# A four-block network: first attention's scores taken batch by batch in four row groups, fifth transpose and second attention's jobs in another order

## The chip, the core and the metric

One core of one Trainium2 chip runs the whole network in one program. The metric is device microseconds; the kernel before took 2283.46 us (median of 3 runs, 2281.19 to 2284.2).

## What is computed

64 sequences of 128 tokens of width 128 pass four blocks, each added to its input. Both attentions take their keys and values from a context of 77 rows per sequence; all is float32.

```python
def _L0_xattn_ref(q, k, v, Wq, Wk, Wv, Wo, bo):   # 16 heads of 8
    attn = softmax(einsum('bnhc,bmhc->bhnm', qh, kh) * SCALE)
    return einsum('bhnm,bmhc->bnhc', attn, vh).reshape(B, QL, DIM) @ Wo.T + bo
def _L1_xattn_ref(q, k, v, mask, Wq, Wk, Wv, Wo, bo):   # 16 heads of 64
    dots = where(mask, -max, einsum('bhid,bhjd->bhij', qh, kh) * scale)
    return einsum('bhij,bhjd->bhid', softmax(dots), vh) @ Wo + bo
x = x + _L0_xattn_ref(_layernorm(x), ctx_1024, ctx_1024, ...)
x = x + _L0_ffn_ref(_layernorm(x), ...)     # eight dense experts, GELU, gated
x = x + _L1_xattn_ref(_layernorm(x), ctx_1024, ctx_1024, mask, ...)
x = x + _L1_ffn_ref(_layernorm(x), ...)     # the best two of eight experts, SwiGLU
```

## The kernel before

The blocks run one after the other: `first_attention`, `dense_experts`, `fused_attention` (the second attention, with the routing of the last block worked in), `routed_experts`. Each engine has its own hand-written program; semaphores join them. A float32 product is made of three passes over parts hi and lo of both operands (`passes`, lines 60 to 62).

**First attention.** A *batch* is one sequence. It is worked as two *units* of 8 heads; unit `n` is half `u = n % 2` of batch `n // 2`. Eight units (four batches) make a *group*, 16 groups in all. Every engine walks over *slots* `n`, and the group's other work (context transposes `ct`, keys `k`, values `v`, queries `xt` and `q`, output `ot`, `y`, and for the next block `nt`, `lg`: the *fronts*) is laid into slots by a table: within a group slot 0 has ct, 1 k, 2 nt and v, 3 lg and ot, 4 xt, 5 q, 6 y, and 7 none. In slot `n` TensorE does, in this order: four transposes of unit `n-1`'s probabilities (line 641); the scores of unit `n+1` (lines 60 to 62, tile `S`); the values product of unit `n-2` (line 658; five chunks, which the trace records as ten matmuls); the fifth transpose of unit `n-1` (line 646); the slot's fronts. `kbd` holds a group's keys block-diagonally: row `8*head + c`, and for each of the 8 heads of a unit its own 77 columns. A unit's scores take the 64 rows of its heads and 616 columns, in two matmuls of 308 columns per pass, one PSUM bank each: six matmuls. `S` has four banks, two per unit, so that the scores of unit `n` wait for VectorE's subtraction of unit `n-2` (`sub_done`).

The four transposes and the fifth share the PSUM tile `PT`. ScalarE copies the four (line 373), then TensorE may make the fifth, ScalarE copies that (line 375), and then the next unit's four may begin. In slot `n` ScalarE does: the exponential of unit `n` (line 367), copy 373 and copy 375 of unit `n-1`, then its part of the slot's fronts (cast 362, 354, 352, copy 346). VectorE does the softmax's maximum and subtraction of unit `n+1` (lines 476, 480), the lower parts of the fronts, layer statistics, and the normalisation of a finished batch. SyncE spreads keys and values into `kbd` and `VB` with DMAs of a few rows each (lines 252, 261).

**Second attention.** Again 128 units in 16 groups; a *half* is four units (8 heads of four batches). Keys and values of a half are made one half ahead by *jobs*: eight `k` (a head's keys, three passes of 308 columns; ScalarE and VectorE write the parts of `K`), six `v` (`v, t, q`: rows `t` of the values of four heads, three passes of 512 columns; ScalarE copies them to `VR`). `jobs_of(half, i)` says which are in the half's `i`-th slot. In slot `n` TensorE does the scores of unit `n+1` (first the mask, line 1459), the four transposes of `n-1`, two jobs, the fifth transpose, the other jobs, and the values product of `n-1` (line 1490), whose last chunk waits for ScalarE's second copy. Before the first scores of a half TensorE waits for all eight of its `k`. SyncE sends the values through DRAM to lay their rows out anew (`flatten`, lines 913 to 924). For the routing, `rt` and `lg` of a finished group make its router logits; after a chunk of groups five steps a to e (VectorE) rank the tokens, and GpSimd sends every token's row to its place with an indirect DMA (`send`, line 977), two or three in a slot.

## Time and profile before

| | |
|---|---|
| median of 3 runs | 2283.46 us |
| profiled execution: own time, span | 2290.36 us, 2288.6 us |
| TensorE busy, weight loads busy | 1984.9 us (87%), 1651.7 us (72%) |
| VectorE, ScalarE, GpSimd busy | 71%, 46%, 31% of the span |
| mean granted clock of TensorE | 0.947 |

The times of the rows below are microseconds from the start of the span. PEld is TensorE's loading of weights, which runs beside its matmuls; each matmul has a load of its own, so the starts of the loads show the order and the pace of the engine. Matmuls are pipelined and their recorded ends are modelled, so that one starts before the one ahead has ended.

### The profile page before, as it was taken

To read this page: it belongs to the slowest core of one execution; us is meant where nothing else is said; L and a number is where in the kernel's file an instruction comes from. 1 tells how busy PE (TensorE), PEld (TensorE's weight loads), DVE (VectorE), ACT (ScalarE), POOL (GpSimd) and SP (SyncE) were. 2 spreads that over 40 slices of the span, in tenths; PEclk is the share of its full clock that TensorE was granted. 3 is DMA by queue.
4 is the path that set the end of the run, shared out by engine and by line. 5 is a ranking of instruction groups with operands and counts; after the bars stand their busy time and mean duration, and the time that the engine had idled before them with its cause. 6 is when DMAs were issued, how large, how long until landed. Compare 5 with 4: busy or idle time off the path is not lost. (4 is left out here: it accounts for less than half of the span.)

```text
span 2288.6 us, 36173 instructions
## 1 busy us (share of the span) xinstructions
PE 1984.9 (87%) x11726; PEld 1651.7 (72%) x11726; DVE 1631.4 (71%) x3467; ACT 1059.8 (46%) x2067; POOL 719.4 (31%) x711
## 2 busy tenths in 40 slices
PE   5999999995898999967999899899998179999991
PEld 4888888884666777756888788788877157777770
DVE  4667777773887777745888888888888247777775
ACT  2444544442444444424555455455554046556550
POOL 3222222221332000001223364264265514444441
PEclk9989999997999999978999999999999589999995
DMA  2111111120994000023444354344444156666656
GB/s 45 29 28 29 32 32 32 31 53 2 393 398 168 0 0 0 0 46 102 123 125 123 111 143 124 113 134 135 119 130 114 33 174 213 218 200 208 210 187 220
DMA packets 349320, 261.83 MB, mean 114 GB/s; under 512 B 89494, under 2 KB 308890, under 8 KB 343969
## 3 DMA queue, kind: packets, MB, share of 16 engines
q1 hardware_dynamic: 322768, 206.87, 31.5%
q10 hardware_dynamic: 17296, 35.94, 4.1%
q0 software_dynamic: 9088, 16.94, 2.3%
q8 instruction: 87, 1.43, 0.3%
q14 instruction: 81, 0.66, 0.1%
HBM read 141.78 MB, written 111.83 MB: 111 GB/s over the span
## 5 line engine op out<-in xcount | busy, mean ns | idle before, releaser
L1993 ACT ACTIVATE E_G<-E_U,B 128x512 f32<-128x512 f32 x256 | 176.5, 689 | 232.0 <-PE E_U L62 230.1
L952 POOL TENSOR_TENSOR L_Pm<-L_Pm,L_inv 128x616 f32<-128x616 f32 x128 | 155.7, 1217 | 312.6 <-DVE L_inv L1176 311.9
L1674 POOL DMA_INDIRECT slots_out<-E_YS,E_XI x156 | 167.5, 1074 | 255.9 <-DVE E_YS L1707 218.0
L60 PE MATMUL E_Y<-E_GP,E_W 128*128 128x512 f32 x412 | 177.4, 431 | 47.0 <-DVE E_GP L1963 36.1
L1692 DVE SCALAR_TENSOR_TENSOR E_G<-E_U,E_BI,E_SL 128x512 f32<-128x512 f32 x156 | 117.1, 751 | 114.7 <-ACT E_SL L1742 92.9
L1963 DVE TENSOR_TENSOR E_GP<-E_G,E_GP 128x512 fp32r<-128x512 f32 x256 | 191.8, 749 | 8.8
L1062 ACT COPY L_PTs<-L_PT 128x512 f32<-128x512 f32 x128 | 75.2, 587 | 264.1 <-PE L_PT L1469 262.4
L1490 PE MATMUL L_Y<-L_VF,L_PTs 128*128 128x128 f32 (+1 forms) x1280 | 175.1, 280 | 20.2 <-ACT L_PTs L1067 20.1
L1490 PEld LDWEIGHTS L_Y<-L_VF,L_PTs 128*128 128x128 f32 (+1 forms) x1280 | 161.1, 192 | 37.7 <-ACT L_PTs L1067 25.9
L658 PE MATMUL L_O<-L_VB,L_PTs 128*128 128x72 f32 (+1 forms) x1280 | 177.5, 286 | 0.4 <-ACT L_PTs L375 0.4
L658 PEld LDWEIGHTS L_O<-L_VB,L_PTs 128*128 128x128 f32 (+1 forms) x1280 | 158.5, 197 | 23.8 <-issue 23.8
L1742 ACT ACTIVATE E_SL<-E_U,E_BI 128x512 f32<-128x512 f32 x156 | 107.5, 689 | 142.3 <-PE E_U L62 77.3
L62 PE MATMUL E_Y<-E_GP,E_W 128*128 128x512 f32 x412 | 165.1, 401 | 0.0
L61 PE MATMUL E_Y<-E_GP,E_W 128*128 128x512 f32 x412 | 164.6, 400 | 0.0
L60 PEld LDWEIGHTS E_Y<-E_GP,E_W 128*128 128x128 f32 x412 | 78.3, 190 | 113.7 <-DVE E_GP L1963 52.7
L1961 DVE CAST E_GP<-E_G 128x512 fp32r<-128x512 f32 x256 | 119.4, 466 | 55.2 <-ACT E_G L1993 54.4
L476 DVE TENSOR_REDUCE L_top<-L_S 128x8 f32<-128x616 f32 x128 | 102.2, 798 | 65.7 <-PE L_S L62 65.7
L977 POOL DMA_INDIRECT slots_in<-L_shared,L_POS x128 | 126.5, 988 | 44.0 <-issue 32.0
L1163 DVE TENSOR_REDUCE L_top<-L_S 128x8 f32<-128x616 f32 x128 | 101.8, 795 | 52.9 <-PE L_S L62 52.7
L60 PE MATMUL E_U<-E_XT,E_W 128*128 128x512 f32 x312 | 130.8, 419 | 3.1 <-DMA E_W<-weight_parts 2.8
L1056 ACT ACTIVATE L_Pm<-L_Pm 128x616 f32<-128x616 f32 x128 | 91.9, 718 | 83.9 <-DVE L_Pm L1167 83.9
L375 ACT COPY L_PTs<-L_PT 104x128 f32<-104x128 f32 x128 | 34.1, 266 | 199.9 <-PE L_PT L646 199.9
(253 smaller groups left out, 5772.7 us busy)
## 6 DMA issues: line engine op xcount, KB each, us to landing
E_W<-weight_parts SPq DMA_DIRECT2D x39, 1024.0 KB, 6.0
slots_in<-E_blank ACTq DMA_DIRECT2D x1, 35100.0 KB, 139.2
L_VF<-values_flat SPq DMA_DIRECT2D x128, 256.0 KB
E_W<-weight_parts SPq DMA_DIRECT2D x39, 512.0 KB, 6.9
values_flat<-L_VR SPq DMA_DIRECT2D x64, 308.0 KB
E_XI<-slots_in SPq DMA_DIRECT2D x39, 260.0 KB, 2.8
E_YI<-slots_out SPq DMA_DIRECT2D x16, 512.0 KB, 6.6
L_VF<-values_flat SPq DMA_DIRECT2D x128, 52.0 KB
```

The lines of the kernel that those rows point to most:

```text
L60: nc.tensor.matmul(out, left[0], right[0], start=start, stop=False)
L61: nc.tensor.matmul(out, left[0], right[1], start=False, stop=False)
L62: return nc.tensor.matmul(out, left[1], right[0], start=False, stop=stop)
L658: last = pe.matmul(O[:, u * HH * VW:(u + 1) * HH * VW], PTs[0:rows, n % 2, c, :], VB[0:rows, g % 2, j, c, :, u, :], start=c == 0, stop=c = ...
L952: nc.gpsimd.tensor_tensor(p, p, inv[:, n % PB].unsqueeze(2).to_broadcast([P, HH, KL]), ALU.mult).then_inc(p_done, 1)
L977: nc.gpsimd.indirect_dma_start(prep.XS, bass.IndirectOffsetOnAxis(ap=POS[:, k, g0 * GB + b:g0 * GB + b + 1], axis=0), XN[:, c % 2, b, k, : ...
L1490: last = pe.matmul(Y[:, j * P:(j + 1) * P], PTs[0:rows, n % 2, c, :], VF[0:rows, n % FB, c, :], start=False, stop=s == 1 and c == CH - 1, ...
L1674: nc.gpsimd.indirect_dma_start(prep.YD, bass.IndirectOffsetOnAxis(ap=XI[:, i % XB, j, P:P + 1].bitcast(U32), axis=0), YS[i % 2][:, j, :], ...
L1692: nc.vector.scalar_tensor_tensor(G[:, n % 2, :], U[:, n % 2, 1, :], BI[:, i % XB, NC + c:NC + c + 1], SL[:, n % 2, :], ALU.add, ALU.mult). ...
L1961: nc.vector.tensor_copy(GP[0][:, c % 4, :], G[:, c % 4, :]).then_inc(h_done, 1)
L1963: nc.vector.tensor_tensor(GP[1][:, c % 4, :], G[:, c % 4, :], GP[0][:, c % 4, :].bitcast(F32), ALU.subtract).then_inc(l_done, 1)
L1993: nc.scalar.activation(G[:, c % 4, :], U[:, c % 4, :], ACT.Gelu, bias=dense.B1[:, c:c + 1]).then_inc(g_done, 1)
```

## The change

In the first attention a batch's two units have their scores taken together, every second slot: the 128 rows of heads are taken as four groups of 32 rows (four heads, 308 columns each), each with a bank of `S` of its own, and the twelve matmuls go round the four groups three times, once per pass. `kbd` needs half the columns. The scores of batch `b` wait for the subtraction of both units of batch `b-1`. The values product is split: chunks 0 and 1, the fifth transpose, chunks 2 to 4.

In the second attention the jobs of a half are put 2k+2v, 3k+1v, 3k+1v, 2v (before: 2k+2v three times, then 2k); `rt` and `lg` come two slots later, and with them the routing steps and the sends; SyncE's `flatten` follows the values' new slots, and the context and the mask of a group are loaded some slots earlier.

```diff
@@ first_attention
-        kbd = [sb(f"kbd{i}", [P, 2, GB, HW], F32R) for i in range(2)]
+        kbd = [sb(f"kbd{i}", [P, 2, GB, 4 * KL], F32R) for i in range(2)]
...
-                        sp.dma_start(kbd[g % 2][rows, :, :, head % HH * KL:(head % HH + 1) * KL].bitcast(F32),
+                        sp.dma_start(kbd[g % 2][rows, :, :, head % 4 * KL:(head % 4 + 1) * KL].bitcast(F32),
...
-                def scores(n):
-                    g, j, u = n // 8, n // 2 % GB, n % 2
-                    if n % 8 == 0:
+                def scores(b):
+                    g, j = b // GB, b % GB
+                    if j == 0:
                         wait_released(pe, ("q", g))
                         pe.wait_ge(kbd_loaded[g % 2], 16 * NH * (g // 2 + 1))
-                    if n >= 2:
-                        pe.wait_ge(sub_done, n - 1)
-                    rows = slice(64 * u, 64 * u + 64)
-                    x = [x[rows, (g * GB + j) * P:(g * GB + j + 1) * P] for x in XT]
-                    for q in range(2):
-                        last = passes(nc, S[:, n % 2, q, 0:4 * KL], x,
-                                      [kbd[g % 2][rows, i, j, 4 * KL * q:4 * KL * (q + 1)] for i in range(2)])
-                    last.then_inc(s_full, 1)
+                    if b:
+                        pe.wait_ge(sub_done, 2 * b)
+                    for i, (x, k) in enumerate(((0, 0), (0, 1), (1, 0))):
+                        for u in range(2):
+                            for q in range(2):
+                                rows = slice(64 * u + 32 * q, 64 * u + 32 * q + 32)
+                                last = pe.matmul(S[:, u, q, 0:4 * KL], XT[x][rows, b * P:(b + 1) * P],
+                                                 kbd[g % 2][rows, k, j, :], start=i == 0, stop=i == 2)
+                            if i == 2:
+                                last.then_inc(s_full, 1)
 
                 def transposes(n):
                     pe.wait_ge(exp_done, n + 1)
...
-                def values(n):
+                def values(n, chunks):
                     g, j, u = n // 8, n // 2 % GB, n % 2
                     if n % 8 == 0:
                         pe.wait_ge(vb_loaded[g % 2], 16 * len(PIECES) * (g // 2 + 1))
                     if n >= 2:
                         pe.wait_ge(norm_done, n // 2)
                     pe.wait_ge(pt_done, 2 * n + 2)
-                    for c in range(CH):
+                    for c in chunks:
                         rows = P if c < CH - 1 else LASTROWS
                         last = pe.matmul(O[:, u * HH * VW:(u + 1) * HH * VW], PTs[0:rows, n % 2, c, :],
                                          VB[0:rows, g % 2, j, c, :, u, :], start=c == 0, stop=c == CH - 1)
-                    last.then_inc(val_done, 1)
+                    if CH - 1 in chunks:
+                        last.then_inc(val_done, 1)
 
                 for key in fronts[-1]:
                     front(key)
...
                 for n in range(SLOTS):
                     if 1 <= n <= NU:
                         transposes(n - 1)
-                    if n + 1 < NU:
-                        scores(n + 1)
+                    if n + 1 < NU and n % 2:
+                        scores((n + 1) // 2)
                     if 2 <= n <= NU + 1:
-                        values(n - 2)
+                        values(n - 2, (0, 1))
                     if 1 <= n <= NU:
                         last_transpose(n - 1)
+                    if 2 <= n <= NU + 1:
+                        values(n - 2, (2, 3, 4))
                     for key in fronts.get(n, ()):
                         front(key)
 
@@ fused_attention
-        if i == 3:
-            return [("k", half, 6), ("k", half, 7)]
-        return [("k", half, 2 * i), ("v", half, i, 0), ("k", half, 2 * i + 1), ("v", half, i, 1)]
+        if i == 0:
+            return [("k", half, 0), ("v", half, 0, 0), ("k", half, 1), ("v", half, 0, 1)]
+        if i == 1:
+            return [("k", half, 2), ("v", half, 1, 0), ("k", half, 3), ("k", half, 4)]
+        if i == 2:
+            return [("k", half, 5), ("v", half, 1, 1), ("k", half, 6), ("k", half, 7)]
+        return [("v", half, 2, 0), ("v", half, 2, 1)]
...
     for g in range(NG - 1):
-        schedule(8 * g + 12, ("rt", g))
-        schedule(8 * g + 13, ("lg", g))
+        schedule(8 * g + 14, ("rt", g))
+        schedule(8 * g + 15, ("lg", g))
     for c, (g0, groups) in enumerate(CHUNKS[:-1]):
-        at = 8 * (g0 + groups) + 6
+        at = 8 * (g0 + groups) + 8
         for i, part in enumerate("abc"):
             routing[at + i] = (part, c)
         schedule(at + 3, ("cnt", c))
...
+                inputs(1)
                 for n in range(NU):
-                    if n % 8 == 0 and n // 8 + 1 < NG:
-                        inputs(n // 8 + 1)
-                    half, t = (n + 1) // 4 + 1, (n + 1) % 4
-                    if half < 2 * NG and t < 3:
-                        flatten(half, t)
+                    if n % 8 == 3 and n // 8 + 2 < NG:
+                        inputs(n // 8 + 2)
+                    half, i = (n + 1) // 4 + 1, (n + 1) % 4
+                    if half < 2 * NG and i != 1:
+                        flatten(half, max(i - 1, 0))
 
             @block.gpsimd
             def _(pool):
```

TensorE in the first attention, slots 6 and 7 of a group, before (L_S are the scores, L_O the values product, L641 and L646 the transposes):

```order
L641 MATMUL L_PT<-ident,L_Pm 128x128 x4
L60 MATMUL L_S<-L_kbd,XT 128x308
L61 MATMUL L_S<-L_kbd,XT 128x308
L62 MATMUL L_S<-L_kbd,XT 128x308
L60 MATMUL L_S<-L_kbd,XT 128x308
L61 MATMUL L_S<-L_kbd,XT 128x308
L62 MATMUL L_S<-L_kbd,XT 128x308
L658 MATMUL L_O<-L_VB,L_PTs 128x72 x5
L646 MATMUL L_PT<-ident,L_Pm 104x128
L604 MATMUL L_R<-L_bo_bf,L_three 128x512
L609 MATMUL L_R<-L_W,XT 128x128 x12
L641 MATMUL L_PT<-ident,L_Pm 128x128 x4
```

and now (the engine has moved two lines down in the file):

```order
L643 MATMUL L_PT<-ident,L_Pm 128x128 x4
L660 MATMUL L_O<-L_VB,L_PTs 128x72 x2
L648 MATMUL L_PT<-ident,L_Pm 104x128
L660 MATMUL L_O<-L_VB,L_PTs 128x72 x3
L604 MATMUL L_R<-L_bo_bf,L_three 128x512
L609 MATMUL L_R<-L_W,XT 128x128 x12
L643 MATMUL L_PT<-ident,L_Pm 128x128 x4
L633 MATMUL L_S<-L_kbd,XT 128x308 x12
L660 MATMUL L_O<-L_VB,L_PTs 128x72 x2
L648 MATMUL L_PT<-ident,L_Pm 104x128
L660 MATMUL L_O<-L_VB,L_PTs 128x72 x3
```

Slot 6 has no scores any more, slot 7 those of both units; the fifth transpose stands between the second and third chunk of the values.

VectorE in the second attention, the slot with `i` = 3 that also carries xt and ct (L1163 and L1167 are the softmax; L1156 the lower part of a `k`), before:

```order
L1163 TENSOR_REDUCE L_top<-L_S 128x8
L1167 TENSOR_TENSOR L_Pm<-L_S,L_top 128x616
L1156 TENSOR_TENSOR L_K<-L_R,L_K 128x4x77
L1173 TENSOR_REDUCE L_den<-L_Pm 128x8
L1176 RECIPROCAL L_inv<-L_den 128x8
L1156 TENSOR_TENSOR L_K<-L_R,L_K 128x4x77
L1147 TENSOR_TENSOR L_xT<-L_R,L_xT 128x512
L1151 TENSOR_TENSOR L_cT<-L_R,L_cT 128x308
L1216 TENSOR_SCALAR L_ve<-MV 128x4
```

and now, from the end of the slot ahead:

```order
L1166 TENSOR_TENSOR L_K<-L_R,L_K 128x4x77 x2
L1125 TENSOR_SCALAR L_xn<-X,L_mv,L_rstd 128x128 x4
L1173 TENSOR_REDUCE L_top<-L_S 128x8
L1177 TENSOR_TENSOR L_Pm<-L_S,L_top 128x616
L1183 TENSOR_REDUCE L_den<-L_Pm 128x8
L1186 RECIPROCAL L_inv<-L_den 128x8
L1157 TENSOR_TENSOR L_xT<-L_R,L_xT 128x512
L1161 TENSOR_TENSOR L_cT<-L_R,L_cT 128x308
L1226 TENSOR_SCALAR L_ve<-MV 128x4
```

The half's last two `k` stood in this slot, the second behind the sums (L1173); now they stand at the end of the slot ahead.

GpSimd at the end of the second attention (L952 is the last unit's weighting, L957 the root that the last group's layer norm needs), before:

```order
L977 DMA slots_in<-L_shared,L_POS 69120x130 x2
L952 TENSOR_TENSOR L_Pm<-L_Pm,L_inv 128x616
L977 DMA slots_in<-L_shared,L_POS 69120x130 x10
L957 TENSOR_TENSOR L_rstd<-L_ve,minus_half 128x4
L966 COPY L_shared<-L_shared 128x4x128
```

and now:

```order
L987 DMA slots_in<-L_shared,L_POS 69120x130
L962 TENSOR_TENSOR L_Pm<-L_Pm,L_inv 128x616
L987 DMA slots_in<-L_shared,L_POS 69120x130 x14
L967 TENSOR_TENSOR L_rstd<-L_ve,minus_half 128x4
L976 COPY L_shared<-L_shared 128x4x128
```

Fourteen sends stand between the last weighting and the root where ten did.

## Rows read from the trace of the kernel before

**Rows 1.** Busy time of each engine in two stretches of the first attention; PEclk is the granted clock.

```profile
core 0: us, PE busy (x) PEld busy (x) DVE busy (x) ACT busy (x) POOL busy (x), PEclk, DMA share, GB/s
120.00:130.00 10.00, 10.00 (x43) 8.79 (x43) 4.71 (x13) 2.84 (x7) 4.15 (x5) 0.53 0.19 21
...
200.00:350.00 150.00, 147.18 (x1116) 128.93 (x1116) 110.29 (x257) 73.90 (x153) 47.06 (x52) 1.00 0.18 30
```

**Rows 2.** First attention, TensorE's weight loads in time: start, us, engine, line, tile, [idle before].

```profile
286.92 0.42 PEld L641 LDWEIGHTS L_PT<-ident,L_Pm 128*128 128x128 f32 x4
...
313.15 0.48 PEld L641 LDWEIGHTS L_PT<-ident,L_Pm 128*128 128x128 f32 x4 [0.16 <-issue]
...
315.90 0.17 PEld L646 LDWEIGHTS L_PT<-ident,L_Pm 128*104 128x104 f32 x1
...
317.59 0.42 PEld L641 LDWEIGHTS L_PT<-ident,L_Pm 128*128 128x128 f32 x4
318.18 0.18 PEld L60 LDWEIGHTS L_S<-L_kbd,XT 64*128 64x128 f32 x1 [0.17 <-issue]
318.29 0.19 PEld L61 LDWEIGHTS L_S<-L_kbd,XT 64*128 64x128 f32 x1
318.43 0.19 PEld L62 LDWEIGHTS L_S<-L_kbd,XT 64*128 64x128 f32 x1
...
319.22 1.19 PEld L658 LDWEIGHTS L_O<-L_VB,L_PTs 128*128 128x128 f32 x10 [0.18 <-issue]
320.29 0.17 PEld L646 LDWEIGHTS L_PT<-ident,L_Pm 128*104 128x104 f32 x1
321.09 0.42 PEld L641 LDWEIGHTS L_PT<-ident,L_Pm 128*128 128x128 f32 x4 [0.63 <-issue]
...
324.57 0.42 PEld L641 LDWEIGHTS L_PT<-ident,L_Pm 128*128 128x128 f32 x4 [0.30 <-issue]
```

**Rows 3.** First attention, ScalarE's work in order of time.

```profile
313.47 0.59 ACT L362 CAST XT<-L_R 128x512 fp32r<-128x512 f32 x1 [0.44 <-PE L_R L62]
...
314.57 0.58 ACT L373 COPY L_PTs<-L_PT 128x512 f32<-128x512 f32 x1
...
321.84 0.59 ACT L373 COPY L_PTs<-L_PT 128x512 f32<-128x512 f32 x1
```

**Rows 4.** First attention, weight loads of the value projection, 77 columns each.

```profile
301.04 0.15 PEld L62 LDWEIGHTS L_R<-L_W,XT 128*77 128x77 f32 x1
301.11 0.15 PEld L60 LDWEIGHTS L_R<-L_W,XT 128*77 128x77 f32 x1
```

**Rows 5.** Second attention, 1100 to 1740 us, TensorE's waits: us in total, times, longest.

```profile
PE L_S L1459 <- DVE L_K L1156: 20.6, 24, 1.0
PE L_Y L1490 <- ACT L_PTs L1067: 16.5, 22, 2.4
```

**Rows 6.** Second attention, TensorE's matmuls in order of time.

```profile
1408.66 0.49 PE L1490 MATMUL L_Y<-L_VF,L_PTs 104*128 104x128 f32 x2 [0.23 <-ACT L_PTs L1067]
1410.11 0.29 PE L1459 MATMUL L_S<-L_mb,ident_bf 128*128 128x308 bf16 x1 [0.97 <-DVE L_K L1156]
...
1411.59 0.39 PE L60 MATMUL L_R<-L_cT,L_A 128*128 128x308 f32 x1
...
1412.10 0.39 PE L60 MATMUL L_R<-L_VW,L_cT 128*128 128x512 f32 x1
...
1412.80 0.27 PE L1474 MATMUL L_PT<-ident,L_Pm 128*104 128x128 f32 x1
```

**Rows 7.** End of the second attention, GpSimd's and VectorE's work in order of time.

```profile
1778.33 1.01 POOL L977 DMA_INDIRECT slots_in<-L_shared,L_POS  x1 [0.16 <-issue]
...
1789.74 0.95 POOL L977 DMA_INDIRECT slots_in<-L_shared,L_POS  x1 [0.30 <-issue]
...
1791.80 0.35 DVE L1211 TENSOR_SCALAR L_shared<-X,MV,L_rstd 128x128 f32<-128x128 f32 x1 [8.97 <-POOL L_rstd L957]
```

**Rows 8.** Second attention, SyncE's DMA issues in order of time, one half.

```profile
1415.34 0.89 SPq L913 DMA_DIRECT2D values_flat<-L_VR  x2
...
1436.84 0.75 SPq L913 DMA_DIRECT2D values_flat<-L_VR  x2
```

## Prediction

> **What bounds the kernel now.** I first read the busy time by stretches, then each attention's order of time, then the waits. The change touches two of the four blocks, the first attention (about 30 to 535 us) and the second (about 1060 to 1780 us); the others keep their code. In the first attention TensorE is busy 147.2 of 150 us and VectorE 110.3 [rows 1]: the clock is full, and TensorE's order sets the pace. A group of eight slots lasts 317.59 - 286.92 = 30.67 us [rows 2]. The slot that starts at 317.59 reads off the weight loads [rows 2]: transposes and the gap behind them 0.59; the scores, from their first load to the values' first load, 1.04; values 1.07 for ten loads; the fifth transpose at 2.70. Then 0.80 until the next transposes, 0.63 of it idle: ScalarE must copy the fifth transpose first. That slot has no front; the next one (to 324.57) has only ct and takes 3.48, the same. A long front covers that chain: slot 6 with y takes 317.59 - 313.15 = 4.44. In the second attention TensorE waits 20.6 us for VectorE's `K` ahead of a half's scores and 16.5 us for ScalarE's copy ahead of the last value chunk, in 640 us [rows 5]. Both fall in the slots with `i` = 3, which have only two `k`: after the last value chunk the scores start 0.97 late [rows 6].
>
> **First attention, part by part.** The scores' count stays: twelve matmuls a batch. Their stretch X, from first load to the values' first load, is the unknown, since no row shows two row groups side by side. By the rows for one unit [rows 2], the first load takes 0.11, each further matmul 0.14, and 0.23 lie behind the last start. Twelve in single file: 0.11 + 11 x 0.14 + 0.23 = 1.88. Four at once, three rounds: 0.11 + 2 x 0.14 + 0.23 = 0.62. If only the loads stay in single file, at the 0.11 of a 128-column load: 11 x 0.11 + 0.23 = 1.44. The fastest pace at which any row shows load and matmul pairs issued is 0.07 [rows 4]: 11 x 0.07 + 0.23 = 1.00. I take 1.00: four groups on different rows and banks have nothing to share but the issue, and of the four values this is the one that a row shows as an issue pace. An upper end beyond single file is a gap of 0.18, as now stands between scores and values [rows 2], at each of the eleven changes of row group: 1.88 + 11 x 0.18 = 3.86.
>
> On this point the Trainium skill has two rules. "TensorE: Matmul & The Clock Gate", section on LDWEIGHTS, says that a load of 32 rows costs as much as one of 128, since the columns count; taken alone it makes X 1.44, against this change. The same page, in its part on packing small matmuls, says that loads overlap with running matmuls where the row group differs, and has 3.07 times the pace for four groups; an estimate by that is 3 x 4 x 0.14 / 3.07 + 0.34 = 0.89. No run here shows either yet.
>
> A slot's end then follows from when the fifth transpose can start. In a slot with scores TensorE is ready at 0.59 + X + 4 x 0.107 = 1.02 + X, without at about 0.42 + 0.43 = 0.85. But ScalarE's copy must be done: it ends 1.34 after the slot's start where no cast comes ahead (321.84 + 0.59 - 321.09), and 2.00 where the slot ahead had a front with a cast (cast at 313.47, copy ends at 315.15) [rows 3]. Behind the fifth transpose (0.11) now stand six value matmuls (0.64), so that the next transposes start 0.80 later at the earliest, as now, or after 0.75 and the front.
> - Slot 7: 1.02 + 1.00 = 2.02, + 0.80 = 2.82 for 3.50: -0.68.
> - Slot 0: 1.34 + 0.1 = 1.44, + 0.75 and ct's 0.33 (idle 0.30 with it, 0.63 without [rows 2]) = 2.52 for 3.48: -1.0.
> - Slot 6: 2.00 + 0.1, + 0.75, and y as before (1.57) = 4.42 for 4.44: nothing. The scores are gone, but ScalarE's cast, exponential and copy take their place: the fifth transpose moves only from 2.75 to 2.10, and the values moved behind it use that up.
> - Slots 1 to 5 are of slot 6's kind, or have scores beside such a chain (2.02 against 2.0): about -0.1 each, an estimate, -0.55 in all.
>
> That is -2.25 a group. VectorE needs 110.3 / 150 x 30.67 = 22.6 us a group [rows 1], 5.6 for two mean slots, more than the 5.3 that slots 7 and 0 then last, and now it also waits for each batch's scores behind its second subtraction; elsewhere it has statistics or a lower part to do meanwhile. I give back 0.3: **-1.95 a group**. With 15.3 groups (the first runs at the start-up's pace) this is **-30 us**. The halved `kbd` clearing and SyncE's spreading (same sixteen DMAs) lie off the path: nothing.
>
> **Second attention.** A `k` costs 1412.10 - 1411.59 = 0.51, a `v` 1412.80 - 1412.10 = 0.70 [rows 6]. A half's work stays the same; 0.37 of it goes into the slot with the hole. The last two `k` are done a slot earlier, so the wait on `K` goes; the slot is longer, so the copy is there in time for the last value chunk. Both waits together: 37.1 us in 640, some 40 in the stage. VectorE gets three `k` in the slots that also hold its statistics and its scaling; late next is its softmax there, for which the light slots behind leave room. During the routing steps, which now begin in just those slots, part stays. I take **-36 us**. At the end there is a price: four more sends stand ahead of the root, at (1789.74 - 1778.33) / 9 = 1.27 each, and VectorE already waits 8.97 there [rows 7]: **+5 us**, all on the path, since the last routing follows.
>
> Sum: -30 - 36 + 5 = -61 on the profiled execution's 2290.4, 2229.4; it lies 6.9 above the median shown, so against the median **2222.5**. A measurement of this kernel tells about 0.2%, 4.6 us, from no change.
>
> **The rivals.**
> - *Loads in single file* (X = 1.44): the four slots with scores grow by up to 0.44, 4 x 0.44 x 15.3 = 27 us: 2249. For it speaks that the values' loads already run at 0.107 each [rows 2]; against it, that the rows of different groups are disjoint. With no overlap at all (X = 1.88) 54 us: 2276.
> - *SyncE becomes the second attention's bound.* A half's round of DMAs lasts 1436.84 - 1415.34 = 21.5 us [rows 8]; without the two waits on `K` and the copy (37.1 in 640 [rows 5], so 1.2 in 21.5) TensorE wants 20.3. If the round can't shrink, nothing of the 36 comes and the price at the end stays: 2258. Against it: part of the round is SyncE waiting for values and buffers that now come in another order.
> - *Every change of row group drains the engine*: the gap of 0.18 at each (X = 3.86). Then 2.86 x 4 x 15.3 = 175 us more: 2398, slower. It decides from X = 2.0 on, where the first attention has lost as much as the second gains. For it speaks that both borders of the scores show such a gap; against, that these borders change the number of rows in use, which the change leaves at 32 all through the twelve.
> - *The clock falls.* Where it stood at 0.53, 43 matmuls ran in 10 us for 74 at full clock [rows 1]. TensorE now waits more, by over a microsecond in slots 2, 4 and 6. If the low clock held in a third of the first attention, it would cost some 100 us; above 0.2 of it the kernel is slower. Against it: the dip in the rows came at a busy share of 10 in 10, not in a pause.
>
> **How the numbers follow.** Forecast 0.60; loads in single file or no overlap 0.22; SyncE 0.09; drain 0.05; clock 0.04. The range goes from 2204 (X = 0.62 gives 3 us, and all 40 and the routing's share come in the second attention) to 2262 (single-file loads and 12 us less from the second). Faster by over 0.2%: 0.60 + 0.22 + 0.09 less 0.06 for errors of the sum, 0.85; within 0.2% 0.05; slower 0.10.
>
> **What would show it.** Twelve score loads that begin within 0.8 us, four matmul starts close together; the fifth transpose about 2.0 after the transposes in nearly every slot but 0; a group near 28.7 us. In the second attention, no wait on `K` ahead of the scores and some 41 us a group (twice 20.3) where no routing runs; at the end a wait of VectorE for the root of 14 us for 9. Wrong would be the forecast if the scores of a batch took 1.4 or more, if VectorE instead of ScalarE's copy ended TensorE's waits in most slots, or if TensorE waited for `VF` or ScalarE for SyncE's writes.

## The result, and the profile after

The changed kernel takes **2202.53 us** (median of 4 runs, 2197.66 to 2211.27) for 2283.28 before: a ratio of **0.9641, 95% interval 0.9617 to 0.9665**. The forecast was 2222.5 with a range from 2204 to 2262: the direction was right, but 81 us were gained and not 61, and the time lies 1.5 us below the range. Medians and ratios, here and below, leave out runs that took over 1.5% longer than the fastest of the same kernel. The profiled execution took 2197.86 us (span 2196.1); against the one before (2288.6) that is 92.5 less, and not 81, since this one lies 4.7 below its median and that one 6.9 above its own. Where the 92.5 come from, by the starts of the same instructions in both traces:

| stretch | before | after | difference | forecast |
|---|---|---|---|---|
| start to the third group's `ct` | 74.0 | 60.1 | -13.9 | 0 |
| thirteen groups, third to sixteenth `ct` | 403.2 | 374.3 | -28.9 | -30 with the next row |
| sixteenth `ct` to the dense block's first cast | 97.3 | 91.5 | -5.8 | (in the row above) |
| dense block, and up to the second attention | 470.7 | 467.9 | -2.8 | 0 |
| second attention, first to last scores | 727.5 | 681.7 | -45.8 | -36 |
| last scores to the routed block's first transposes | 68.3 | 73.3 | +5.0 | +5 |
| routed block | 447.6 | 447.3 | -0.3 | 0 |

**First attention.** TensorE's weight loads of slots 7 and 0, to be read beside [rows 2]:

```profile
282.99 0.42 PEld L643 LDWEIGHTS L_PT<-ident,L_Pm 128*128 128x128 f32 x4
283.57 0.45 PEld L633 LDWEIGHTS L_S<-L_kbd,XT 32*128 32x128 f32 x12 [0.17 <-issue]
284.20 0.52 PEld L660 LDWEIGHTS L_O<-L_VB,L_PTs 128*128 128x128 f32 x4 [0.18 <-issue]
284.60 0.17 PEld L648 LDWEIGHTS L_PT<-ident,L_Pm 128*104 128x104 f32 x1
...
285.40 0.42 PEld L643 LDWEIGHTS L_PT<-ident,L_Pm 128*128 128x128 f32 x4
286.78 0.52 PEld L660 LDWEIGHTS L_O<-L_VB,L_PTs 128*128 128x128 f32 x4 [0.96 <-DVE L_On L468]
287.51 0.13 PEld L648 LDWEIGHTS L_PT<-ident,L_Pm 128*104 128x104 f32 x1 [0.21 <-ACT L_PTs L373]
...
288.52 0.43 PEld L643 LDWEIGHTS L_PT<-ident,L_Pm 128*128 128x128 f32 x4
```

From the first score load (283.57) to the values' first (284.20) X is 0.63 us, and 0.62 or 0.63 in nearly every batch whose twelve loads follow each other. The trace's single records show three rounds: four loads begin within 0.01 us (283.573 to 283.583), four more 0.11 later, the last four 0.15 after those. The fifth transpose stands at 1.61 in slot 7, which lasts 2.41 for 3.50. Slot 0 lasts 3.12: its values wait 0.96 for VectorE's normalisation. A group takes 27.90 us at the full clock for 30.66. By slot from 0 to 7: 3.12, 3.03, 3.93, 4.45, 3.17, 3.35, 4.44, 2.41 after; 3.49, 3.50, 4.13, 4.55, 3.55, 3.50, 4.44, 3.50 before. TensorE's waits between 60 and 480 us (us in total, times, longest) show the new bound:

```profile
PEld L_PT L648 <- ACT L_PTs L373: 35.3, 80, 1.1
PEld L_O L660 <- DVE L_On L468: 22.2, 34, 1.0
```

The fifth transpose now waits for ScalarE's copy of the other four in nearly every slot 0, 2, 3, 4 and 6 and in half of the slots 5 (80 of 118 slots), and in none of 1 and 7. And the clock, which stood at 1.00 in [rows 1] over 200 to 350 us, does not hold; three stretches (same columns as there), the last of the second attention:

```profile
242.00:252.00 10.00, 9.35 (x49) 8.17 (x49) 5.72 (x14) 3.87 (x9) 4.16 (x5) 0.52 0.17 22
...
200.00:350.00 150.00, 135.79 (x1167) 117.94 (x1166) 113.91 (x274) 77.58 (x161) 47.60 (x56) 0.93 0.19 34
...
1053.00:1094.00 41.00, 41.00 (x297) 37.02 (x296) 35.70 (x84) 23.98 (x55) 13.56 (x14) 1.00 0.44 124
```

Between 60 and 440 us the granted clock falls to the lower of its two levels (1.2 GHz for 2.4) six times, for 3.4 to 10.2 us each by the trace's clock records; six of the thirteen groups last 29.2 to 31.6 us and together lose 13.5. Before, it fell once, for 13.7 us, and one group lost 6.

**Second attention.** TensorE is busy in 41.00 of 41.00 us. A group without routing takes 40.9 for 43.65, and those with sends 40.9 too, for 44.92. No wait on `K` ahead of the scores is left; of [rows 5] the wait for ScalarE's copy stays between 1048 and 1660 us, nearly whole but in the routing stretches alone:

```profile
PE L_Y L1500 <- ACT L_PTs L1077: 14.5, 11, 2.1
```

Before, there was a third wait beside the two of [rows 5] (same stretch and columns): `rt`'s transposes waited for VectorE's `K`, six times, in groups with routing or sends.

```profile
PE L_R L1419 <- DVE L_K L1156: 5.4, 6, 1.1
```

**Tail.** GpSimd's sends run up to the root, and VectorE, which waited 8.97 in [rows 7], waits 13.76 (the first rows GpSimd's, the last VectorE's view):

```profile
1697.83 0.95 POOL L987 DMA_INDIRECT slots_in<-L_shared,L_POS  x1 [0.30 <-issue]
1698.80 1.06 POOL L967 TENSOR_TENSOR L_rstd<-L_ve,minus_half 128x4 f32<-128x4 f32 x1
...
1699.89 1.12 DVE L1221 TENSOR_SCALAR L_shared<-X,MV,L_rstd 128x128 f32<-128x128 f32 x4 [13.76 <-POOL L_rstd L967]
```

**Start-up.** Not on the list of the prediction: transposes of the same kind take 0.7 to 0.9 us in the first groups and 0.42 later. TensorE's loads before:

```profile
45.40 0.72 PEld L641 LDWEIGHTS L_PT<-ident,L_Pm 128*128 128x128 f32 x4
...
67.70 0.42 PEld L641 LDWEIGHTS L_PT<-ident,L_Pm 128*128 128x128 f32 x4 [0.62 <-issue]
```

and after:

```profile
42.83 0.71 PEld L643 LDWEIGHTS L_PT<-ident,L_Pm 128*128 128x128 f32 x4
45.96 0.42 PEld L643 LDWEIGHTS L_PT<-ident,L_Pm 128*128 128x128 f32 x4
```

TensorE works at about half its later pace until 64.5 us before, and until 44.5 after. The column of the granted clock reads 1.00 there, but it has nothing to read: the trace's clock records begin at 64.5 us before and at 44.5 after, in both with the rise to 1.00, and a stretch without a record counts as 1.00. The loads of four transposes take 0.71 to 0.87 us ahead of the first record and 0.71 to 1.08 in recorded falls, so the start-up is a stretch at the lower clock level.

### The profile page after: what moved, and what is told of

It is laid out like the page before. It is cut to its first block and busy times, and to the rows that moved or that the text cites. A ratio compares the mean times of both kernels' runs of the same rounds, so it can differ in the third digit from the quotient of the medians.

```text
span 2196.1 us, 36298 instructions
## 1 busy us (share of the span) xinstructions
PE 1889.4 (86%) x11726; PEld 1577.1 (72%) x11726; DVE 1604.1 (73%) x3467; ACT 1061.1 (48%) x2067; POOL 714.6 (33%) x711
## 3 DMA queue, kind: packets, MB, share of 16 engines
q8 instruction: 88, 1.44, 0.3%
## 5 line engine op out<-in xcount | busy, mean ns | idle before, releaser
L60 PE MATMUL E_Y<-E_GP,E_W 128*128 128x512 f32 x412 | 177.3, 430 | 45.7 <-DVE E_GP L1973 35.3
L660 PE MATMUL L_O<-L_VB,L_PTs 128*128 128x72 f32 (+1 forms) x1280 | 193.8, 284 | 20.6 <-DVE L_On L468 15.4
L660 PEld LDWEIGHTS L_O<-L_VB,L_PTs 128*128 128x128 f32 (+1 forms) x1280 | 170.5, 199 | 43.4 <-DVE L_On L468 24.7
L60 PE MATMUL E_U<-E_XT,E_W 128*128 128x512 f32 x312 | 130.8, 419 | 2.7 <-DMA E_W<-weight_parts 2.7
L1183 DVE TENSOR_REDUCE L_den<-L_Pm 128x8 f32<-128x616 f32 x128 | 101.7, 795 | 39.2 <-ACT L_Pm L1066 38.8
L61 PE MATMUL E_U<-E_XT,E_W 128*128 128x512 f32 x312 | 124.1, 398 | 0.0
L62 PE MATMUL E_U<-E_XT,E_W 128*128 128x512 f32 x312 | 123.8, 397 | 0.0
```

The lines of the kernel that those rows point to most:

```text
L60: nc.tensor.matmul(out, left[0], right[0], start=start, stop=False)
L61: nc.tensor.matmul(out, left[0], right[1], start=False, stop=False)
L62: return nc.tensor.matmul(out, left[1], right[0], start=False, stop=stop)
L660: last = pe.matmul(O[:, u * HH * VW:(u + 1) * HH * VW], PTs[0:rows, n % 2, c, :], VB[0:rows, g % 2, j, c, :, u, :], start=c == 0, stop=c = ...
```

## Experiments

Each kernel is the changed one, or the one before, with one edit. "Group" is the time from one `ct` to the next at the full clock; falls of the clock are counted in the first attention up to its last groups, 60 to 440 us. The kernels were timed on several chips, each beside the kernel before, so a ratio compares better from row to row than a median.

| kernel | median, us | ratio to before, 95% | group | falls |
|---|---|---|---|---|
| first attention alone changed | 2245.79 | 0.9817 (0.9781 to 0.9852) | 27.9 | 7 |
| second attention alone changed | 2250.38 | 0.9844 (0.9818 to 0.9869) | 30.7 | 2 |
| changed, rt, lg, routing at old slots | 2205.94 | 0.9670 (0.9635 to 0.9705) | 27.9 | 5 |
| changed, root ahead of most sends | 2192.80 | 0.9596 (0.9567 to 0.9625) | 27.9 | 6 |
| changed, pauses filled | 2210.73 | 0.9689 (0.9650 to 0.9727) | 27.9 | 4 |
| changed, values whole | 2163.54 | 0.9470 (0.9439 to 0.9502) | 25.7 | 1 |
| before, values split (5 of 10 runs) | 2268.89 | 0.9913 (0.9881 to 0.9944) | 29.0 | 2 |
| changed, each row group's passes in succession | 2200.75 (one run) | | 27.9 | 6 |
| changed, split in slots 1 to 6 alone | 2211.61 | 0.9652 (0.9614 to 0.9690) | 27.9 | 7 |
| changed, split in slots 7 and 0 alone | 2162.31 | 0.9452 (0.9412 to 0.9493) | 25.7 | 0 |
| values whole, and root ahead of most sends | 2158.79 | 0.9419 (0.9387 to 0.9450) | 25.7 | 1 |
| the kernel before, once more | 2283.30 (one run) | | 30.7 | 1 |

### The two halves by themselves

The first of these two kernels has the changed `first_attention` and the second attention as it was, the other the reverse.

> The changed first attention with the second attention as it was. Theory: the two parts of the change are worth what the two traces show of each, and do not depend on one another: the stretch to the first dense cast gives about 49 us (14 of it before the third ct, 29 in thirteen groups), the second attention and its tail stay at 727 and 68 us; time about 2283 - 49 - 3 = 2231 us. Rival: part of the gain of the second attention comes only from what the first leaves behind (code or clock), or the other way round: then this kernel lies over 5 us off 2231, and the kernel with the second part alone is off by the same.

> The first attention as it was, with the reordered jobs of the second. Theory: first to last scores of the second attention fall from 727.5 to about 682 us, the tail grows from 68.3 to 73.3, so about 2283 - 46 + 5 = 2242 us, and the start-up stays at 74 us to the third ct. Rival: the start-up's 14 us have nothing to do with the first attention's code but with how the program as a whole is laid out: then the third ct comes at about 60 us here too, and the time is about 2228.

Measured: 2245.79 and 2250.38; both gained less than expected (14.8 and 8.4 us less). Both lie over 5 us off, which is the rival's sign. But the expected sums were taken from two traces 92.5 us apart, 12 more than the medians, and the product of the two ratios is 0.9664 for the whole change's 0.9641 (0.9617 to 0.9665): the halves add within the noise, which leaves room for some ten microseconds that they give only together. In the traces the stages stand as expected. First alone: third `ct` at 58.1, sixteenth at 433.4, and the second attention with its old groups of 43.6. Second alone: groups of 40.9, and 679.0 us from the first unit's transposes to the last's, for 679.5 with both parts. That trace is of its longest run, 2283.43, with two falls of the clock of 48 and 41 us in the first attention, so only stages at the full clock are read from it. The third `ct` comes at 66.2 there, between 60.1 and 74.0, so the rival on the start-up is not settled by it. The missing time of the first lies behind its last groups: in ten microseconds there TensorE issued 51 matmuls at the lower clock,

```profile
480.00:490.00 10.00, 10.00 (x51) 9.68 (x47) 4.90 (x10) 2.84 (x6) 0.00 (x0) 0.50 0.01 2
```

and the second attention's first transposes stand 9.6 us later than in the changed kernel (1012.1 for 1002.5), though the sixteenth `ct` came 1.0 earlier. So a run's time holds some ten microseconds of such falls, and single differences under that are read here from stages.

### Second attention: jobs, and the routing two slots later

```diff
-        schedule(8 * g + 14, ("rt", g))
-        schedule(8 * g + 15, ("lg", g))
+        schedule(8 * g + 12, ("rt", g))
+        schedule(8 * g + 13, ("lg", g))
...
-        at = 8 * (g0 + groups) + 8
+        at = 8 * (g0 + groups) + 6
```

> The changed kernel, but rt, lg and the routing stay at the slots they had (two slots earlier). Theory: the reordering of the k and v jobs takes the wait on K away and nearly the whole gain of a normal group (43.65 to 40.9); the moved rt is worth about the 1.27 us that each of seven groups with sends lost, some 9 us, and the four more sends ahead of the root at the end are gone again (5 us); so first to last scores about 690 us, tail 68, time about 2206. Rival: rt and lg in the slot that now has only two v jobs are what makes the group short (no slot is empty then): then normal groups stay above 42 and the time is above 2220.

Measured: 2205.94. Groups without routing take 40.9 to 41.4 and the tail has VectorE's wait of 8.97 again, so the new order of the `k` and `v` jobs, with the loads that follow it, takes the wait on `K` ahead of the scores away and makes the groups short without the moved routing, and 5 us are back at the end, as the theory had it. From the first unit's transposes to the last's it takes 12.3 us more (691.8 for 679.5), as expected in size, but not at the expected place: groups with sends take 40.9 to 42.6 with `rt` at its old slot, so most of the 1.27 us that they lost before was the old jobs' too. What the move is worth lies in the routing: its two groups take 45.4 + 47.0, 46.4 + 45.9 and 46.4 + 46.2 here, 88.7 to 88.8 a pair in the changed kernel, 3.6 to 3.9 us less each time. This is read from the traces; the two times, 2205.94 and 2202.53, are too close to tell.

### The tail

```diff
-                for c, i in sending.get(NU, ()):
+                left = sending.get(NU, [])
+                for c, i in left[:2]:
                     send(c, i)
                 root2(NG - 1)
                 twin(NG - 1)
+                for c, i in left[2:]:
+                    send(c, i)
```

> The changed kernel, but at the end only two of the sends that are left stand ahead of the last group's root, the others behind it. Theory: the sends ahead of the root are on the path of the tail, VectorE's wait of 14 us for the root falls to about 3, and the sends behind it run while VectorE and TensorE do the last routing, where GpSimd stood idle 11.9 us; the tail of 73.3 falls to about 62 and the time by about 11 us, to about 2191. Rival: the sends behind the root only delay GpSimd's part of the last routing by as much: time 2202, tail 73.

Measured: 2192.80, 9.7 less than the changed kernel. VectorE's wait:

```profile
1696.64 1.11 DVE L1224 TENSOR_SCALAR L_shared<-X,MV,L_rstd 128x128 f32<-128x128 f32 x4 [3.67 <-POOL L_rstd L967]
```

3.67 for 13.76, and from the last unit's transposes to the routed block's 9.9 us less: eight sends of the 1.27 of [rows 7] were on the path, and behind the root they cost nothing. The theory holds; the +5 of the change was part of a larger wait that the kernel before had too.

### The clock: pauses filled

```diff
+                    for c in range((1, 0, 3, 0, 3, 0, 1, 0)[(n + 2) % 8] if 0 in chunks else 0):
+                        pe.matmul(O[:, u * HH * VW:(u + 1) * HH * VW], PTs[:, n % 2, 0, :],
+                                  VB[:, g % 2, j, 0, :, u, :], start=True, stop=True)
```

> The changed kernel with matmuls that compute nothing new: the first value chunk of a unit is computed once more (slots 0 and 6 of a group) or three times more (slots 2 and 4) ahead of the real one, each overwritten by the next; they fall where TensorE otherwise waits for ScalarE's copy (0.2 to 0.8 us). Theory: the six falls of the clock in the first attention (13.5 us) come from these pauses of TensorE, so that filled pauses take most of them away: at most two dipped groups, normal groups within 0.3 of 27.9, third to sixteenth ct about 366 us for 374, time about 2194. Rival: the falls have nothing to do with the pauses (what else runs, or chance): five or more dipped groups as now, time 2202 or above, as the extra matmuls then only cost.

Measured: 2210.73, with runs from 2199 to 2226. Normal groups still take 27.9, so the extra matmuls did fall into pauses, and from 258 to 314 us, at the full clock, TensorE is busy 53.1 of 56 us for 50.1; the fifth transpose still waits 10.5 us of 35.3. But the clock fell four times: neither theory's count. All four begin 11.9 to 12.6 us behind a `ct`, and the six of the changed kernel 11.7 to 13.7 behind one, behind slots 2 and 3, where TensorE had waited for the copy. But the one fall of the kernel before begins 12.6 behind a `ct` too, without these waits, so the place does not tell. The test doesn't settle it.

### Packing and splitting apart

The change has two parts in the first attention: scores of both units packed, and value chunks 2 to 4 put behind the fifth transpose. Values whole again, in the changed kernel:

```diff
-                        values(n - 2, (0, 1))
+                        values(n - 2, (0, 1, 2, 3, 4))
                     if 1 <= n <= NU:
                         last_transpose(n - 1)
-                    if 2 <= n <= NU + 1:
-                        values(n - 2, (2, 3, 4))
```

> The changed kernel with all five value chunks ahead of the fifth transpose, so the packed scores alone. Theory: the packing takes 0.42 us out of each slot with scores and 1.0 out of those without, but there VectorE and ScalarE's copy stand in the way; alone it gives about half of the 2.77 us a group: a group of 29.2 us at full clock, time about 2222. Rival: the packing is the whole gain (the split only moves the wait): a group of 28.0, 2203.

Measured: **2163.54**, 39 us faster than the whole change: both theories wrong. The shortest groups take 25.7 us, 2.2 less than with the split (others at the full clock up to 26.6; 1.9 less in the mean), and the clock fell once. From the third to the sixteenth `ct` it takes 36.2 us less; some 12 of them, an estimate from the longer groups, are the falls. And the split alone, in the kernel before:

```diff
-                        values(n - 2)
+                        values(n - 2, (0, 1))
                     if 1 <= n <= NU:
                         last_transpose(n - 1)
+                    if 2 <= n <= NU + 1:
+                        values(n - 2, (2, 3, 4))
```

> The kernel before with nothing but the value chunks split around the fifth transpose. Theory: slots 7 and 0 end 0.7 us earlier, the others stay bound by the chain cast, exponential, copy or by the scores of every slot: a group of 29.2 us for 30.66 at full clock, time about 2283 - 1.46 x 15.3 = 2261. Rival: without the packing TensorE itself is full (98 per cent busy before), so the split gives under 0.5 a group: 2276 or more.

Measured: ten runs from 2249 to 2307 with a median of 2281, so that the time settles little; the ratio of 0.9913, some 20 us, is of the five fastest. The trace, of the longest run, has a group of 29.0 at full pace, as the theory had it (29.2). So by the groups the split gains 1.66 us without the packing and loses 2.2 with it. Slot 2 shows why: TensorE's loads and ScalarE's work together, first of the changed kernel,

```profile
291.55 0.50 PEld L643 LDWEIGHTS L_PT<-ident,L_Pm 128*128 128x128 f32 x4
291.89 0.42 ACT L352 CAST L_kst<-L_R 128x308 fp32r<-128x308 f32 x1 [0.85 <-PE L_R L62]
292.20 0.72 ACT L367 ACTIVATE L_Pm<-L_Pm 128x616 f32<-128x616 f32 x1
292.82 0.58 ACT L373 COPY L_PTs<-L_PT 128x512 f32<-128x512 f32 x1
293.45 0.13 PEld L648 LDWEIGHTS L_PT<-ident,L_Pm 128*104 128x104 f32 x1 [0.80 <-ACT L_PTs L373]
293.52 0.74 PEld L660 LDWEIGHTS L_O<-L_VB,L_PTs 128*128 128x128 f32 x6
...
294.14 0.47 PEld L614 LDWEIGHTS L_R<-ident,L_xn 128*128 128x128 f32 x4
```

then with values whole:

```profile
139.50 0.42 PEld L643 LDWEIGHTS L_PT<-ident,L_Pm 128*128 128x128 f32 x4 [0.24 <-issue]
139.54 0.41 ACT L352 CAST L_kst<-L_R 128x308 fp32r<-128x308 f32 x1 [0.16 <-PE L_R L62]
139.86 0.72 ACT L367 ACTIVATE L_Pm<-L_Pm 128x616 f32<-128x616 f32 x1
139.94 1.19 PEld L660 LDWEIGHTS L_O<-L_VB,L_PTs 128*128 128x128 f32 x10
140.47 0.58 ACT L373 COPY L_PTs<-L_PT 128x512 f32<-128x512 f32 x1
141.10 0.13 PEld L648 LDWEIGHTS L_PT<-ident,L_Pm 128*104 128x104 f32 x1
141.18 0.45 PEld L614 LDWEIGHTS L_R<-ident,L_xn 128*128 128x128 f32 x4
```

Once the scores are short, a slot is a ring: the front's product, ScalarE's cast, exponential and copy, the fifth transpose, the next front. With the split TensorE stands idle 0.80 ahead of the fifth transpose and then puts six value loads (293.52 to 294.14, 0.62) between it and the next front; ScalarE, at the start of the slot, had waited 0.85 for the product of the front before. Whole, the ten loads run beside ScalarE's work, and the front follows the fifth transpose at once: 2.99 us for 3.93. TensorE's waits between 60 and 440 us there:

```profile
PEld L_PT L643 <- issue: 23.9, 75, 0.6
PEld L_O L660 <- DVE L_On L468: 16.6, 40, 0.8
...
PEld L_PT L648 <- ACT L_PTs L373: 0.4, 1, 0.4
```

The wait of the fifth transpose (31.1 us between 60 and 440 in the changed kernel) is 0.4; the next transposes wait instead, at most 0.6, in the slots without a long front (as at 321.09 in [rows 2]).

To test the ring, the split was put back in some slots only:

```diff
+                    early = 2 if n % 8 in (1, 2, 3, 4, 5, 6) else 5
                     if 2 <= n <= NU + 1:
-                        values(n - 2, (0, 1))
+                        values(n - 2, range(early))
                     if 1 <= n <= NU:
                         last_transpose(n - 1)
-                    if 2 <= n <= NU + 1:
+                    if 2 <= n <= NU + 1 and early < 5:
                         values(n - 2, (2, 3, 4))
```

> The changed kernel with the value chunks split around the fifth transpose in slots 1 to 6 of a group alone; in 7 and 0 all five stand ahead of it. Theory: with the scores packed, a slot runs in a ring: the front ends, ScalarE casts it, then takes the exponential and the copy, the fifth transpose waits for the copy, and the next front comes only behind the fifth transpose. Three value chunks (0.64 us) behind the fifth transpose lie on that ring, ahead of it beside ScalarE's work; so the split costs in the slots with fronts, and this kernel has nearly the whole loss: a group of 27.5 to 28.1 us at full clock and six or so falls of the clock, time 2200. Rival: the loss is the wait of values for VectorE's normalisation in the short slots 7 and 0: a group near 25.7, time 2165.

and with `(7, 0)` in place of `(1, 2, 3, 4, 5, 6)`:

> The changed kernel with the split in slots 7 and 0 alone, whole in 1 to 6. Theory: the ring through the front is free of the value chunks, slot 7 ends 0.68 earlier and slot 0, which then waits for VectorE, gives back 0.55: a group of 25.6 us (25.7 without any split), time 2162. Rival: as above, the loss of the split sits in these two slots: a group near 27.5, time 2195.

Measured: 2211.61 with groups of 27.9, and 2162.31 with groups of 25.7. The loss lies in the slots with fronts, as the theory said. In the first of the two, slot 2 waits as before,

```profile
266.88 0.13 PEld L648 LDWEIGHTS L_PT<-ident,L_Pm 128*104 128x104 f32 x1 [0.76 <-ACT L_PTs L373]
```

and in the second slot 7 ends 0.68 earlier, but slot 0's values then wait for VectorE, so that nothing is left of it:

```profile
236.40 0.42 PEld L643 LDWEIGHTS L_PT<-ident,L_Pm 128*128 128x128 f32 x4
237.79 0.52 PEld L660 LDWEIGHTS L_O<-L_VB,L_PTs 128*128 128x128 f32 x4 [0.97 <-DVE L_On L468]
```

These kernels bear on the clock as well. In 200 to 350 us with values whole,

```profile
200.00:350.00 150.00, 140.36 (x1287) 121.33 (x1286) 125.62 (x304) 86.12 (x177) 52.11 (x61) 0.99 0.21 36
```

TensorE does more in the same time (1287 matmuls for 1167) and the granted clock is 0.99 for 0.93. The falls go with the split in slots 1 to 6 of packed kernels (four to seven falls in the seven kernels that have it, the one with filled pauses among these, none or one in the three that have not; one or two in the four with unpacked scores). That the pauses cause them is not shown: with values whole TensorE pauses too, 23.9 us ahead of the four transposes, and at the full clock (258 to 314 us) it is busy 52.0 of 56 us, less than the 53.1 of the filled kernel, whose clock fell four times.

### How four row groups run

```diff
-                    for i, (x, k) in enumerate(((0, 0), (0, 1), (1, 0))):
-                        for u in range(2):
-                            for q in range(2):
-                                rows = slice(64 * u + 32 * q, 64 * u + 32 * q + 32)
+                    for u in range(2):
+                        for q in range(2):
+                            rows = slice(64 * u + 32 * q, 64 * u + 32 * q + 32)
+                            for i, (x, k) in enumerate(((0, 0), (0, 1), (1, 0))):
...
-                            if i == 2:
-                                last.then_inc(s_full, 1)
+                        last.then_inc(s_full, 1)
```

> The changed kernel with each row group's three passes in succession, four times, instead of four groups in turn. Theory: what runs side by side are neighbours in the order that lie in different row groups; three passes in a row on the same rows then go at 0.14 each as for one unit, and only the change of group overlaps: a stretch of 4 x 2 x 0.14 + 0.34 = 1.5 us from the first score load to the values for 0.62. Rival: TensorE looks far enough ahead, or each row group has its own line of work, and the order does not matter: 0.62 again.

Measured: one run, 2200.75, groups of 27.9, and

```profile
255.19 0.47 PEld L633 LDWEIGHTS L_S<-L_kbd,XT 32*128 32x128 f32 x12 [0.17 <-issue]
255.84 0.30 PEld L659 LDWEIGHTS L_O<-L_VB,L_PTs 128*128 128x128 f32 x2 [0.18 <-issue]
```

a stretch of 0.65 here, 0.64 or 0.65 in nearly every batch whose twelve loads follow each other. The rival holds: three passes in a row on the same rows don't hold the other groups up. The single records show the same three rounds of four, now 0.010 us from one load of a round to the next for 0.003: the four first passes begin within 0.03 us, though in the program's order the other two passes of the group ahead stand between each and the next. So matmuls of different row groups start here out of the program's order.

### A version that beats both, and the start-up

Values whole, and the root ahead of all but two sends, as in the two diffs above:

> The packed scores with all value chunks ahead of the fifth transpose, and the last group's root ahead of all but two of the sends left. Theory: both gains add, 39 us in the first attention and 10 in the tail: 2202.5 - 39 - 10 = 2153.5, faster than both kernels of the change by over 2 per cent. Rival: the clock takes part of it back (more falls in another place): 2160 or above.

Measured: **2158.79**, 5.8% less than the kernel before and 44 us less than the change. Beside the kernel with values whole alone it is 4.8 us less, where 10 were expected; but the two were timed on different chips, and the ratios (0.9419 and 0.9470) are 11.6 us apart. In the traces the tail is 10 us shorter (64.1 us for 74.2 from the last scores to the routed block's first transposes); against that, this one has a stretch at the lower clock from 54 to 68 us, in the start-up, and the sixteenth `ct` 3.3 us later.

> The kernel before once more, unchanged, for its start-up alone: in the traces so far TensorE works at half its later pace from the start until 39 to 47 us in the eight kernels with packed scores, and until 64, 47 and some 160 us in the three without. Theory: it is chance in a kernel without packing, when the pace rises, so this trace shows another moment than 64 us, the third ct at 60 to 80 and not at 74.0. Rival: the moment belongs to the kernel, 64 us and 74.0 again; then the 13.9 us of the start-up come from the packing in every run.

Measured: one run, 2283.30; the pace rises at 58.7 us, the third `ct` comes at 71.4. Over all twelve kernels and both traces of the record, by the first clock record: packed scores, the clock rises between 39.4 and 45.4 us and the third `ct` comes at 57.9 to 60.8 (ten traces); scores unpacked, it rises at 46.3, 58.7, 64.5 and, for good, 162 us, and the third `ct` comes at 66.2 to 79.0 (four traces). The first attention's code is the same in the first three of these four, so the moment moves from run to run. Of the 13.9 us some 6 stand where the clock rises at about the same time (44.5 with both parts changed and 46.3 with the second attention alone changed, third `ct` at 60.1 and 66.2), and so go with the changed first attention itself; some 8 go with the later rise (46.3 and 64.5, third `ct` at 66.2 and 74.0). The halved clearing of `kbd` is not it: the first score loads begin at 26.2 us before and at 26.3 after. Whether the change also makes the clock rise earlier, as the ten and the four suggest, is not shown: no kernel here changed only what TensorE does before 40 us.

## Why the prediction was right or wrong

- **X, the stretch of the scores: mis-sized.** Forecast 1.00, by the issue pace of 77-column loads (0.07, [rows 4]); measured 0.63, the bound "four at once, three rounds". The failed step is "the fastest pace at which any row shows load and matmul pairs issued is 0.07", taken as a floor: that row was of loads on all 128 rows, and loads on different row groups of 32 begin 0.003 us apart, four at a time. The rivals with loads in single file, no overlap or drained engines fall with it. Against the 1.88 estimated for single file, 0.63 is 3.0 times the pace; the packing part of the Trainium skill's page "TensorE: Matmul & The Clock Gate" has 3.07 for four groups, and the trace agrees, if that is taken on the whole stretch; the prediction's estimate of 0.89 by it took it on the matmuls alone and was too long. The section on LDWEIGHTS of that page in the Trainium skill, that a load of 32 rows costs as much as one of 128, agrees for one load (0.18 us on 32 rows, 0.18 on 64, 0.19 on 128), but the 1.44 made of it does not: loads of different row groups do not queue.
- **What X is worth: mis-sized too.** The range allowed 3 us for 0.62, while the rivals' side priced 0.44 of X at 27; slot 7 alone (2.41 for 2.82) gave 0.41 a group, 6 us. Slots 1 to 5: -1.30 together for -0.55. Slot 0: -0.37 for -1.0, because of VectorE, for which 0.3 a group had been set aside. Slot 6: 4.44 for 4.42. In all -2.77 a group for -1.95. That thirteen groups gave 28.9 us, close to the 30 of the sum, is luck: at the full clock they gave 36, and the falls took 7.5 more than before.
- **The chain through ScalarE: right, and not followed to its end.** The prediction had the fifth transpose wait for the copy at about 2.0 in nearly every slot (measured 1.9 to 2.2, and 1.6 in slot 7) and wrote of slot 6 that "the values moved behind it use that up". That was the loss of 2.2 us a group that the kernel with values whole shows, but the split was never costed against leaving the values where they were.
- **Start-up, for which the sum had no term of its own: 13.9 us**, the largest single miss. The first groups ran at the lower clock, where the packing saves more, and that stretch was 20 us shorter in the trace after; the kernels without packing show that its length moves from run to run.
- **The clock, a rival with 0.04:** it came in part. Six falls cost 13.5 us, not 100, where one had cost 6. Its reason, that TensorE now waits more "in slots 2, 4 and 6", is not shown: with those waits mostly filled the clock still fell four times.
- **Second attention:** half of the mechanism right, the group right (40.9 for "some 41"), the sum 9.8 short. The wait on `K` ahead of the scores went. But the copy's wait, counted as gone with it, stays: 14.5 us of 16.5. Two things made up for more than that. A plain group (no sends, no routing) holds at most 1.9 us of recorded waits before and gained 2.75: a wait cost more than its recorded gap, or something beside the waits got shorter, and no run parts the two. And `rt`'s waits for `K`, 5.4 us, which the sum left out, went as well: the four groups with sends and no routing gained 1.3 more each than a plain one. SyncE as the bound fell: TensorE is busy all the time, so a half's round of DMAs fits into half of 40.9.
- **Tail:** +5.0 as forecast, four sends at 1.27. That others stood on the same path already, VectorE's 8.97, was in [rows 7] and was not used.
- **Sum:** the forecast for the profiled execution was 2229.4 and it took 2197.9, 31.5 less (20 by the medians; the rest is the choice of the two traces): start-up 13.9, second attention 9.8, first attention's other groups 4.7 (34.7 for 30), dense block and rest 3.1.

## What to carry to other kernels

After an engine's share of a loop is cut, ask again what the ring through the other engines is, and keep off it what can run beside them: the same three value chunks behind a wait gained 1.66 us a group while TensorE was the bound and lost about 2 once ScalarE's chain was. A change of two parts is measured in its parts; here one of them took back 39 us of what the other gives without it. At the end of a stage, put the one instruction that everybody waits for ahead of the queue of those that nobody waits for yet.

## What the runs showed of the hardware

- Twelve matmuls on four row groups of 32 run in three rounds of four, side by side: the four loads of a round begin 0.003 us apart when the groups take turns (0.63 us for the stretch) and 0.010 apart when the program has one group's three passes in succession (0.65).
- In the first 39 to 65 us (162 in one trace) TensorE runs at the lower clock level: the loads of four transposes take 0.71 to 1.08 us there as in recorded falls, and mostly 0.42 at the full clock. The profile's clock column reads 1.00 there because the trace has no clock record ahead of the rise; the duration of a row shows it.
- In the first attention the granted clock fell four to seven times, for 3.4 to 10.2 us each, in packed kernels with the values split in slots 1 to 6, and at most once from 60 us on in packed kernels without, though these do more work in the same time. Neither TensorE's busy time at the full clock (50.1 of 56 us with six falls, 53.1 with four, 52.0 with one) nor the place (mostly 11 to 14 us behind a `ct`, in kernels of every kind) tells them apart, so what makes the clock fall stays open.
